# The columns of an adjacency matrix stored load by load in DRAM, in a graph layer on eight cores

### What is the reference?

```python
def reference(x, adj, W, b):                 # x 8192x256, adj 8192x8192 of 0 and 1 (0.2% ones, ones on the diagonal)
    h = maximum(layernorm(x), 0)             # per row, eps 1e-5
    A = (adj != 0)
    deg = sum(A, axis=0)                     # column sums
    return x + A @ (h @ W + b) / deg[:, None]
```

### What does the change do?

`cols` becomes one flat tensor that holds the loads one behind another, each as a block of 128 partitions x its length. Before, the piece of a partition lay 28,672 bytes behind that of the partition ahead of it, whatever the length of the load; now it lies right behind it (7,168 bytes on for a load of 1,792 values). The host lays the values out so. The number, size, order and destination of the loads are the same.

```diff
     rows = nc.dram_tensor("rows", [ROW_CHUNKS, P, ROW_GROUPS * R], FP32, kind="ExternalInput").ap()
-    cols = nc.dram_tensor("cols", [TILES, P, OTHERS], FP32, kind="ExternalInput").ap()
+    cols = nc.dram_tensor("cols", [TILES * P * OTHERS], FP32, kind="ExternalInput").ap()
...
+        def cols_from(t, first, length):
+            start = P * (t * OTHERS + first)
+            return cols[start:start + P * length].rearrange("(p w) -> p w", p=P)
...
                     _, t, _, first, length = load
-                    sp.dma_start(adj_ring[:, n % SLOTS, 0:length], cols[t, :, first:first + length])\
+                    sp.dma_start(adj_ring[:, n % SLOTS, 0:length], cols_from(t, first, length))\
                       .then_inc(s_adj[n % SLOTS], 16)
...
-        cols_c = rolled(adj[:, first:end])[R:].T.reshape(TILES, P, OTHERS)
+        cols_t = rolled(adj[:, first:end])[R:].T.reshape(TILES, P, OTHERS)
+        blocks = []
+        for t, parts in enumerate(DEG_PARTS):
+            ends = np.cumsum(parts)
+            blocks += [cols_t[t, :, e - n:e].reshape(-1) for e, n in zip(ends, parts)]
+        cols_c = np.concatenate(blocks)
```

### What does the profiler show before the change?

One profiled execution on the slowest core, in us unless ns is written; L12 is line 12 of the kernel. 1 busy time (PEld: TensorE's weight loads), 2 busy tenths in 40 slices (PEclk: granted clock), 3 DMA queues, 4 the chain that ended last, 5 costly groups with the idle time before them and its releaser, 6 DMA issues.

```text
span 226.8 us, 2498 instructions; the slowest of 8 cores (224.7 to 226.8 us)
## 1 busy us (share of the span) xinstructions
PE 155.1 (68%) x688; PEld 73.1 (32%) x688; DVE 166.4 (73%) x344; ACT 66.1 (29%) x119; POOL 37.2 (16%) x23
## 2 busy tenths in 40 slices
PE   0027999999999999999799699899959600000000
PEld 0002444444444443444344244344348500000000
DVE  0379888877876685587876569747587777799785
ACT  0274446353562551515325053250040000000000
POOL 1012530330303313043032122303000000000000
PEclk9999999999999999999999999999979975555555
DMA  5999999999999999999999999999999999999981
GB/s 127 285 329 349 320 318 370 315 337 331 334 340 335 327 333 337 338 305 350 358 319 329 351 326 343 338 325 330 338 332 343 331 339 341 346 338 336 331 296 62
DMA packets 13327, 72.77 MB, mean 321 GB/s; under 512 B 1409, under 2 KB 2818, under 8 KB 9218
## 3 DMA queue, kind: packets, MB, share of 16 engines
q1 hardware_dynamic: 13168, 72.36, 95.5%
q10 hardware_dynamic: 146, 0.26, 0.5%
HBM read 71.57 MB, written 1.05 MB: 320 GB/s over the span
## 4 chain that ended last, share of the span: by engine, by line
DMA 70%; issue 12%; DVE 11%; ACT 4%; SPq 1%; DVEq 1%; ACTq 0%
DMA adj_ring<-rows 42%; DMA adj_ring<-cols 28%; ACT h_full L249 4%; DVE flags L353 3%; DVE veps L316 2%; DVE newt L324 1%; DVE mask L339 1%; SPq L201 1%; DVE x_own L378 1%; DVE mv L313 1%; DVE stats L306 1%; DVE rstd L329 0%; DVE newt L327 0%; SPq L208 0%; DVE shift L332 0%
## 5 line engine op out<-in xcount | busy, mean ns | idle before, releaser
L353 DVE TENSOR_SCALAR_CACHE_REDUCE flags<-adj_ring 128x1792 uint8<-128x1792 f32 (+7 forms) x36 | 64.8, 1810 | 15.7 <-DMA adj_ring<-cols 15.0
L448 PE MATMUL ps_z<-mask,h_hi 128*128 128x512 fp8e5 x256 | 67.4, 387 | 1.2 <-POOL h_lo L230 1.2
L448 PE MATMUL ps_z<-mask,h_lo 128*128 128x512 fp8e5 x256 | 67.0, 385 | 0.0
L339 DVE TENSOR_SCALAR mask<-adj_ring 128x2048 uint8<-128x2048 f32 x32 | 46.3, 1447 | 23.9 <-DMA adj_ring<-rows 23.8
L230 POOL TENSOR_TENSOR h_lo<-h_full,h_hi 128x1024 f16<-128x1024 f32 x16 | 36.4, 2276 | 117.3 <-ACT h_hi L260 117.3
L437 PE MATMUL ps_count<-mask,ones 128*128 128x512 fp8e5 x128 | 33.7, 386 | 19.8 <-DVE mask L339 19.8
L249 ACT ACTIVATE h_full<-x_ring,shift,rstd 128x256 f32<-128x256 f32 x56 | 29.1, 590 | 24.1 <-DVE shift L332 24.1
L448 PEld LDWEIGHTS ps_z<-mask,h_hi 128*128 128x128 f16 x256 | 25.2, 99 | 33.2 <-issue 4.3
L448 PEld LDWEIGHTS ps_z<-mask,h_lo 128*128 128x128 f16 x256 | 25.4, 99 | 31.5 <-issue 2.2
L437 PEld LDWEIGHTS ps_count<-mask,ones 128*128 128x128 f16 x128 | 12.3, 98 | 35.9 <-issue 22.2
L306 DVE BATCH_NORM_STATS2 stats<-x_ring 128x6 f32<-128x256 f32 x56 | 19.6, 413 | 0.0
(11 more groups left out here) (25 smaller groups left out, 41.5 us busy)
## 6 DMA issues: line engine op xcount, KB each, us to landing
adj_ring<-rows SPq DMA_DIRECT2D x32, 1024.0 KB, 21.5
adj_ring<-cols SPq DMA_DIRECT2D x29, 896.0 KB, 17.3
x_ring<-x SPq DMA_DIRECT2D x14, 512.0 KB, 17.2
x_own<-x SPq DMA_DIRECT2D x2, 512.0 KB, 7.2
adj_ring<-cols SPq DMA_DIRECT2D x1, 768.0 KB, 16.4
out<-x_own SPq DMA_DIRECT2D x1, 768.0 KB, 6.5
adj_ring<-cols SPq DMA_DIRECT2D x1, 608.0 KB, 15.3
adj_ring<-cols SPq DMA_DIRECT2D x1, 448.0 KB, 13.4
```

The lines of the kernel that those rows point to most:

```text
L339: nc.vector.tensor_scalar(mask[:, g:g + ROW_GROUPS, :].rearrange("p g r -> p (g r)"), adj_ring[:, n % SLOTS, 0:ROW_GROUPS * R], 0.0, float ...
L353: nc.vector.tensor_scalar(flags[:, i % 2, 0:length], adj_ring[:, n % SLOTS, 0:length], 0.0, None, ALU.not_equal, ALU.add, accum_out=deg_pa ...
L448: last = nc.tensor.matmul(ps_z[fh][ih][:, :], h_part[:, h_slot(g), fh * P:(fh + 1) * P], moving(g, ih), start=(g == 0 and h_part is h_hi), ...
```

### What were the times without the change?

| | |
|---|---|
| time, median of 3 runs | 231.53 us (231.06 to 231.56) |
| span of the profiled execution, slowest core | 226.8 us |
| spans of the 8 cores | 224.7 to 226.8 us |
| bytes moved by the DMA engines, mean rate | 72.77 MB, 321 GB/s |
| share of 16 engines' span, load queue | 95.5% |
| busy: VectorE, TensorE, ScalarE, GpSimd | 166.4, 155.1, 66.1, 37.2 us |
| row load, issue to landing, median | 21.5 us |
| column load of 896 KB, issue to landing, median | 17.3 us |

### What was predicted before the run?

The prediction took the adjacency transfer by DMA as the bound: 29.36 MB of columns at 338.5 GB/s stay 86.7 us, minus 0.1 us at the end, giving 231.4 us, range 229.8 to 232.6.

### Did it help?

New time over old: 0.9966, so close to no change.

The changed kernel takes 230.8 us (median of 20 runs, 229.72 to 231.73) where the kernel before takes 231.5 us (20 runs, 230.67 to 233.22). The ratio is 0.9966, with a 95% interval of 0.9952 to 0.9981: faster by 0.34%, 0.7 us between the medians.

What follows compares the result with a forecast made beforehand.

Steps and rivals of the forecast that it cites:

- The bound: Where the change acts, the adjacency transfer sets the time: DMA holds 70% of the chain that ended last.
- the spaced columns are no slower than the closed rows, so there is no cost to remove: Column loads: spaced columns alone moved 338.5 GB/s, mostly closed rows 334 GB/s, so closing the columns removes no cost.
- the 86.7 us of columns: Column transfer: 29.36 MB at 338.5 GB/s take 86.7 us, claimed to stay so after the change.
- faster by over 0.2%: Whole kernel: outcome of a time more than 0.2% below the kernel before, chance 0.29.
- within 0.2%: Whole kernel: outcome of a time within 0.2% of the kernel before, chance 0.49.
- both prices of the prediction itself: Whole kernel: 229.7 us if closed columns ran at 346 GB/s, 232.7 us if at 334 GB/s.
- The way to the slower side: Column loads: closed blocks served like rows at 334 GB/s, 87.9 us for 86.7, kernel 232.7 us; slower had chance 0.22.
- The way to the faster side: Column loads: closed blocks at 346 GB/s, the quickest stretch's rate, take 84.9 us, kernel 229.7 us.
- The small loads at the end: Last column loads, 128 to 768 KB, at 308 GB/s: closer pieces could give back about 0.1 us.

### Why the prediction came close in time and missed the gain

**The cause of the measured gain: the 29.36 MB of columns move a little quicker, because the 128 pieces of a load lie at another distance in DRAM, 7,168 bytes in place of 28,672.** With the columns alone, read three times over, spaced pieces (28,672 bytes apart) took 279.87 and 282.26 us on two chips, closed ones (7,168 bytes apart) 278.04 and 279.75. That is 1.83 and 2.51 us, and for one reading a third of it, 0.6 and 0.8 us. The kernel gained 0.7 us (231.5 to 230.8 us, ratio 0.9966, interval 0.9952 to 0.9981), so this term is large enough for the whole difference; beside that result the columns weren't timed alone. On the chip where they gave 0.6 us, the whole change gave less: 226.72 us against 227.20, with an interval of 0.9965 to 1.0008 that holds both the first ratio and no change, and 0.25 us in the mean span of the eight cores, with a standard error of 0.1 us. The size of the gain in the whole kernel is thus known only roughly.

**It isn't that the block is closed.** Spaced pieces with 1,024 bytes of padding behind each partition, 29,696 bytes apart, took 279.54 us where closed ones took 279.75 and spaced ones 282.26 on that chip: only the distance differs from the spaced layout (and the tensor is 3.6% larger), and the gain is all there. Pieces only 8,192 bytes apart took 289.41 us. So what counts is where the pieces start, and the order of the four times goes with the number of different starts modulo 8,192: 8 for closed and padded, 2 for spaced, 1 for the slowest. Which power of two it is, isn't shown: "all at the same place modulo 4,096", true of the spaced layout and of the slowest, gives the direction of all four, but would make those two equal, and they are 7.15 us apart. These are runs of the columns alone; in the whole kernel the pad wasn't tried. To move the starts apart is also the direction in which the Trainium skill, page "DMA: Bandwidth & Descriptors", section "Latency and other measured facts", speaks of pitches at large powers of two: it advises padding the pitch by a few KiB or laying tiles out contiguously. These runs agree in kind, at pitches far smaller than the page's 512 KiB and more, and here 1 KiB gave back everything.

**The bound: right.** The prediction said that DMA sets the end, and the rate of the queue alone. In the whole kernel the column loads laid 8,192 bytes apart made it slower by 1.19% (interval 0.92 to 1.46%), 229.43 us against 227.10, with no other change. The DMA engines had work all the time in every layout (share 0.98 to 1.01 on all cores in the stretches of column loads), so a layout shows as GB/s at a nearly full share: 339.9 closed, 337.9 spaced (all but the last tile), 331.9 at 8,192 bytes, means of eight cores from 164 to 212 us, on chips where the kernel before took 227.2, 227.2 and 227.1 us. The Trainium skill, page "HBM Reference", section "Specifications (TRN2)", puts the effective rate of a core at about 358 GB/s with its share of the domain. The rates of these stretches stay under it, and no run here had a core read alone.

**The step that failed: "the spaced columns are no slower than the closed rows, so there is no cost to remove".** The prediction took the stretch of mostly row loads (334 GB/s) as what a closed block gets, and the column stage (338.5) as at least as good. But the two stretches differ in more than the layout. The first also carries x in pieces of 4,096 bytes, and the pieces of a row load lie 8,192 bytes apart. With the change the column stage still ran above the row stretch (339.9 against 337.5 GB/s, means of eight cores on one chip), so the row stretch was no ceiling for a closed block. What had to be compared was the same load in both layouts, among the same neighbours: between 20 and 140 us the mean packet of a column load (7,168 bytes) took 370 ns in the kernel before and 355 ns in the changed one, and in a later pair of runs 367 ns with all but the last tile spaced and 358 ns closed. The row packets of 8,192 bytes beside them took 388, 396, 387 and 387 ns. In the stage of column loads alone the layouts differ less (338.0 ns spaced against 336.6 closed in the later pair, 164 to 212 us), and with the columns alone, on the chip where they gave 0.6 us, the mean packet took 337.9 ns in both, so that there the gain lay between the packets. (A packet is one piece, moved by one DMA engine.) The prediction kept the 86.7 us of columns unchanged and forecast 231.4 us. By the columns alone they shrink by 0.6 to 0.8 us; the time is 230.8, within the range of 229.8 to 232.6.

**How much of the closeness is luck.** The time came close because the whole effect of the layout is small against the range of 2.8 us. What came, faster by over 0.2%, had a chance of 0.29, and "within 0.2%" had 0.49. The range also left out both prices of the prediction itself, 229.7 and 232.7 us.

**The two sides.** The way to the slower side, a closed block served at 334 GB/s and a kernel of 232.7 us, did not come. The way to the faster side was the right mechanism, a quicker rate for the column transfer, but its size was taken from the quickest short stretch (346 GB/s, a gain of 1.8 us), which is over twice what came, and that stretch, 13 to 20 us, has no column packet in it. It was also one core's: the mean of the eight cores there is 332 GB/s.

**The small loads at the end.** The prediction gave them 0.1 us. With only the last tile closed the kernel took 227.17 us against 227.20, ratio 0.9996, interval 0.9977 to 1.0014: a term of this size can't be seen. That the gain isn't theirs rests on the columns alone, where all loads are of 896 KB and the gain is there, and on the mean spans of the eight cores: 224.52 us with the last tile closed, 224.51 for the kernel before and 224.26 with all closed.

**What stays open.** The padded and the 8,192-byte layouts show that where the pieces start matters. Two readings fit: pieces that the 16 engines fetch together meet at the same addresses modulo a power of two, or such a load draws on them unevenly (pieces 8,192 bytes apart never read the last 1,024 bytes of each 8,192). The padded and the 8,192-byte tensors are also 3.6% and 14% larger, and where the tensors lie in DRAM is not on record. The row loads give a hint: their pieces too lie 8,192 bytes apart, but without gaps, and in the kernel with the columns at 8,192 bytes the stretch of mostly row loads moved 334.6 GB/s against 331.9 in the column stretches. The traffic differs in more than this, so it settles nothing. Row loads with a pad of their own would tell the two apart. That wasn't tried.

### What carries over to other kernels?

Where the DMA engines are busy throughout, ask at which distance the pieces of one load lie in DRAM, modulo 4,096 and 8,192, and not whether the load is contiguous; with the columns alone, a pad of 1,024 bytes per partition did what the new layout did. Never take the rate of one kind of traffic as the ceiling of another: time the same load alone in both layouts, which here turned a difference of 0.3%, near the scatter, into one of 0.65 to 0.9% that no two runs contradicted. And before two traces are compared, check that each profiled execution lies as far from its own time as the other; here they differed by more than the effect.

### What did the runs show of the hardware that was not expected?

- A load of 128 pieces of 7,168 bytes moves 3.5% slower with the pieces 8,192 bytes apart than with them 7,168 apart (289.41 against 279.75 us for 96 loads and the same rest), though the stretch that it covers is only 1 MB.
- The spaced and closed streams differ more on the slowest of the eight cores (278.32 to 276.45 us) than on their mean (277.16 to 275.80), so the layout also narrows how far the cores lie apart; with pieces 8,192 bytes apart the profiled cores lay between 281.7 and 287.7 us.
- The share of busy DMA engines reads 1.00 for the spaced and for the closed stream, and the mean packet of 7,168 bytes took 337.9 ns in both on one chip, yet the closed one moved 340.0 GB/s against 338.6: the difference lay in the time between packets.
- The same kernel before took 227.1, 227.2, 228.6 and 231.5 us in four groups of runs. The spread over the groups is 1.9%, over five times the effect.
